# Expert code folded into the probability, shorter threshold search, and the experts' second bias moved from TensorE to VectorE

## The chip, the cores and the metric

One Trainium2 chip, one of its cores. The time is the device time of one execution in microseconds (us), as the median of several executions. The profile is one further execution recorded by the hardware profiler; all rows are read from it. Engines: TensorE (PE, with its weight loads PEld), VectorE (DVE), ScalarE (ACT), GpSimd (POOL) and SyncE (SP), which here issues most DMAs.

## What is computed

64 images of 3 x 224 x 224 are cut into 196 patches each; a shifted patch embedding (layer norm over 3840 terms, then a product to 192 columns), a class token in front (197 tokens per image, 12608 in all), one attention block with 12 heads, and a switch layer of 8 experts with limited capacity. The last part decides the change:

```python
capacity = int(1.25 * N / E)                       # 1970 tokens per expert
probs = softmax(xf @ switch_w + switch_b); prob_max = max(probs); routes = argmax(probs)
# in each expert only the `capacity` tokens of highest prob_max are kept
h = gelu(buf @ w1[e] + b1[e]); o = h @ w2[e] + b2[e]
out = where(keep, o, xf) * prob_max
```

All of it is float32; the kernel splits float32 numbers into two float16 halves ("high" and "low") and adds products of the halves.

## The kernel before

It has four stages. Each engine has its own program, written in order by hand, and waits on semaphores; no scheduler moves anything.

**Start.** SyncE issues the loads in a fixed order: small constants, the patch weights `wr` in eight pieces (`embedding(k)`), with the pixels of the first image `xb` between the fourth and the fifth piece, then the other weights. ScalarE scales the first shift of each piece (`first_shift`, L504), VectorE adds the other four shifts (L999), both piece by piece; then the columns are centred (L1007) and split (L511, L1013), and TensorE makes the first embedding product (L757).

**Images.** A software pipeline over 64 images, 5 images deep. Its last step scatters one record per token (192 values, mean, reciprocal deviation, probability, token number) into a DRAM table sorted by expert, with GpSimd's indirect DMA (L461), and notes the probability and the expert's code of each token in `pall`.

**Plan.** `early_done` is a barrier: every engine waits until PE, DVE, ACT and POOL have drained; POOL drains after its last scatter has landed. Probabilities and codes go through DRAM (`pflat`) into `eb`, where each expert has 16 rows of 788 tokens. VectorE masks them to one expert's own (`pe_e`, L1620), counts, and finds the capacity's threshold by halving an interval 29 times (`STEPS`): one count over 788 values (L1625), one small product on TensorE that adds the 16 rows (L1532), four small VectorE operations. After it come ties, the cut and a table (to L1697). Meanwhile SyncE loads the experts' weights, two experts ahead (`weights(e)`, buffers `f1`, `f2`); it also writes pad records behind the end of each expert's region (L1383, L1385) before the third expert's loads. ScalarE makes the high halves (L1485 to L1488), GpSimd the low ones (`lows(e)`, L1425 to L1431); L1429 and L1487 are for the first bias, which is loaded into a row of `f1`.

**Tiles.** 57 tiles of 256 tokens (`PAIRS`), each of one expert, in a pipeline of 5 steps (`run_tiles`; eight steps unrolled, looped six times). In step s TensorE transposes tile s-1 (L1572), makes the first product of tile s-2 (L1580, 30 matmuls) and the second of tile s-3 (two halves; each begins with a product of ones and the bias `b2s`, L1592, and then has 18 matmuls, L1596). ScalarE: gelu (L1495) and high half (L1500), three times; between the first and the second pair the high half of the normalised tile s (L1508, L1509), between the second and the third the copy of the transposed tile (L1516). VectorE in step s: the output rows of tile s-4 (`orow`, L1714), the normalised tile s (`xn4`, L1721), low halves of the hidden values (`hl`, L1705, three times, with L1729 for tile s before the third), and `base` of tile s (L1736). GpSimd works out which tokens are kept (L1450 to L1465) and scatters the output (L1471). On TensorE and SyncE a register is loaded from a table (`value_load`) to pick the expert or the row.

Of the kernel before, what the change touches and what calls it, by code (L numbers as in the profile page):

```python
# [16 lines left out]
P = 128  # L17
IMAGES, SIDE, PATCH, CH = 64, 14, 16, 3
PATCHES = SIDE * SIDE
# [10 lines left out]
REC = 196  # L30
# [13 lines left out]
STEPS = 29  # L44
# [6 lines left out]
K_FIRST, K_CODE, K_REGION, K_EXPERT, K_PAD, N_CONST3 = 656, 657, 658, 659, 660, 661  # L51


def after(*steps):

    done, total = {}, 0
    for s in steps:
# [7 lines left out]
PLAN = after("onef", "one788", "pe_e", "n_cnt", "n_e", "ntile", "dn", "end", "tails", "start", "sel_a", "vrow", "sel", ("vals", 2), ("rows", 2),  # L65
             "g_cnt", "tie", "tied", "room", "lim", "cut_cnt", "val_lo", "cut", "vals_all", "tables")
SUMS = after("n", "end", "tail", "rows", "g", "before", "cut", "table")
# [30 lines left out]
def build(nc, xt, wraw, graw, braw, tokb, cls, wqkv, bqkv, wout, bout, wsw, bsw, w1, b1, w2, b2, consts, consts3, out):  # L98
    ctx = ExitStack()
    with ctx:  # L100
# [10 lines left out]
        prow = sb("prow", [IMAGES, 2, TOK])  # L111
# [21 lines left out]
        rec = sb("rec", [P, 2, 2, REC])  # L133
# [42 lines left out]
        idx = sb("idx", [P, 2, 2], U32)  # L176
        tokn = sb("tokn", [P, 2])
        records = nc.dram_tensor("records", (DUMMY + PT, REC), F32).ap()
        pflat = nc.dram_tensor("pflat", (2, IMAGES, TOK), F32).ap()
# [8 lines left out]
        c3 = sb("c3", [P, N_CONST3])  # L188
        onef = sb("onef", [P, P])
        cols = {n: sb(n, [P, 1]) for n in ("cnt", "n_e", "ntile", "end", "start", "vrow", "lo", "stepc", "cand", "below", "room", "lim", "cutc")}  # L190
        dn = sb("dn", [P, EXPERTS])
        tails = sb("tails", [P, EXPERTS], U32)
# [8 lines left out]
        f1 = sb("f1", [P, 2, 3, FF])  # L201
# [4 lines left out]
        b2s = sb("b2s", [P, EXPERTS, D], F16)  # L206

        xn4 = sb("xn4", [P, 2, 2, D])
# [8 lines left out]

        area = counting = ctx.enter_context(ExitStack())
        eb = sb("eb", [P, 2, CHUNK])
        pe_e = sb("pe_e", [P, CHUNK])  # L220
        scr = sb("scr", [P, CHUNK])
        tie = sb("tie", [P, CHUNK])
        tied = sb("tied", [P, CHUNK])
        one788 = sb("one788", [P, CHUNK])
        counting.close()
        area = ctx
        xr = sb("xr", [P, 8, 2, REC])
# [41 lines left out]
        def _(sp):  # L269
# [12 lines left out]
            sp.dma_start(xb[:, 0, :, 0:PATCHES], xt[0:1, :, :, :].rearrange("g p k t -> (g p) k t")).then_inc(S["x_in0"], 16)  # L282
            for k in range(KT // 2, KT):
                embedding(k)
            sp.dma_start(brow0[:, :], tokb.partition_broadcast(P)).then_inc(S["tb_in"], 16)
# [16 lines left out]
            sp.dma_start(cst[:, C_COS:C_MULT], consts[:, C_COS:C_MULT]).then_inc(S["cs_in"], 16)  # L302
            def image_in(s, p, half):
# [193 lines left out]
        def _(act):  # L497
            act.wait_ge(S["g_in"], 32)
# [22 lines left out]
            def step(s, p, half):  # L521
                (a, b, m, c, d), (on_a, on_b, on_m, on_c, on_d) = images_of(s)
                if starts(s):
                    for k in range(KT // 2):
                        first_shift(k)
                    act.wait_ge(S["zero"], 3)
                    act.wait_ge(S["x_in0"], 16)
                    act.activation(xs[:, 0, :, 0:PATCHES], xb[:, 0, :, 0:PATCHES], ACT.Copy).then_inc(S["xs_hi"], 1)
                    for k in range(KT // 2, KT):
                        first_shift(k)  # L530
                    act.activation(xsq[:, :, 0:PATCHES], xb[:, 0, :, 0:PATCHES], ACT.Square).then_inc(S["sq"], 1)
                    act.wait_ge(S["mem"], 1)
                    embedding_high()
                    return
# [446 lines left out]
        def _(dve):  # L981
# [19 lines left out]
            dve.wait_ge(S["xs_hi"], 1)  # L1001
            dve.tensor_tensor(xs[:, 1, 0:KT // 2, 0:PATCHES], xb[:, 0, 0:KT // 2, 0:PATCHES], xs[:, 0, 0:KT // 2, 0:PATCHES], ALU.subtract).then_inc(S["xs_lo0"], 1)
# [6 lines left out]
            for k in range(2):  # L1009
# [4 lines left out]
                                         op0=ALU.mult, op1=ALU.subtract).then_inc(S["prep"], 1)  # L1014
            dve.wait_ge(S["prep_ps"], PREP_PS["bw"])
            dve.wait_ge(S["tb_in"], 16)
# [314 lines left out]
        def early_done(eng):  # L1331

            eng.wait_ge(S["early"], 4)
# [18 lines left out]
        def _(sp):  # L1352
            sp.wait_ge(S["prow"], 6)
            sp.dma_start(pflat.rearrange("a i n -> i a n"), prow[:, :, :]).then_inc(S["pf_out"], 16)
            early_done(sp)
            sp.dma_start(c3[:, :], consts3).then_inc(S["c3_in"], 16)
            sp.wait_ge(S["pf_out"], 16)
            for e in range(EXPERTS):
                sp.dma_start(eb[16 * e:16 * e + 16, :, :], pflat.rearrange("a i n -> a (i n)").rearrange("a (c n) -> c a n", c=16)).then_inc(S["eb_in"], 16)  # L1359
            sp.wait_ge(S["f_zero"], 2)  # L1360
            for r in (0, 32):
                sp.dma_start(fb2[r:r + 1, :, :], b2.rearrange("(a e) d -> a e d", a=1)).then_inc(S["b2_in"], 16)

            def weights(e):
                q = e % 2
                wait(sp, S["f_hi"], 4 * (e - 1))
                wait(sp, S["f_lo"], 4 * (e - 1))
# [3 lines left out]
                for r in (64, 96):  # L1371
                    sp.dma_start(f1[r:r + 1, q, 2, :], b1[e:e + 1, :]).then_inc(S[f"f_in{q}"], 16)
                sp.dma_start(f2[:, q, :, :], w2[e].rearrange("(f p) d -> p f d", p=P)).then_inc(S[f"f_in{q}"], 16)
            weights(0)
            weights(1)
            sp.wait_ge(S["padrec"], 1)
            for t in range(2):
                sp.dma_start(records[DUMMY + t * P:DUMMY + (t + 1) * P, :], padrec[:, :]).then_inc(S["pad_out"], 16)
            for q in range(2):
                sp.wait_ge(S[f"sc_done{q}"], 16 * IMAGES)  # L1380
            sp.wait_ge(S["plan"], PLAN["tails"])
            for e in range(EXPERTS):
                end = sp.value_load(tails[0:1, e:e + 1], min_val=0, max_val=DUMMY - PT)  # L1383
                for t in range(2):
                    sp.dma_start(records[bass.ds(end + t * P, P), :], padrec[:, :]).then_inc(S["tail_out"], 16)  # L1385
# [464 lines left out]
```

## Time and profile before

| | us |
|---|---|
| median of 3 runs | 1874.04 (1870.83 to 1877.27) |
| the profiled execution, its own time | 1873.62 |
| its span in the profile | 1871.8 |
| PE busy | 1648.6 (88%) |
| DVE busy | 1447.6 (77%) |
| ACT busy | 1280.3 (68%) |
| POOL busy | 1351.6 (72%) |

The shares are averages over four stages with different limits. In the 40 slices of the page PE is at 9 tenths from the fifth slice to the 29th and again from the 33rd to the 39th; it falls to 1 tenth in two slices around 1400 us, which is the plan. So the question of every edit is in which stage it lies and what ends last there.

### The profile page before, as it was taken

The numbers are of one execution on the slowest core, as the hardware profiler recorded it, in microseconds if no ns is written. First come the engines' busy times: TensorE is split into PE (matmuls) and PEld (weight loads), VectorE is DVE, ScalarE is ACT, GpSimd is POOL, SyncE is SP. The second block draws the span as 40 slices with busy tenths as digits, with TensorE's granted clock in tenths as the row PEclk, the third lists the DMA queues.
The fourth block names the chain that finished last, engine by engine and source line by source line (L and its number), as shares of the span: only waits on it lengthen the run. The fifth ranks groups of instructions, "written<-read, shape, count | busy, mean of one in ns | idle before, by whom it ended". The sixth has DMA issues, their size and how long they took to land. (4 is left out here: it accounts for less than half of the span.)

```text
span 1871.8 us, 64783 instructions
## 1 busy us (share of the span) xinstructions
PE 1648.6 (88%) x19502; PEld 1276.6 (68%) x19503; DVE 1447.6 (77%) x4070; ACT 1280.3 (68%) x2417; POOL 1351.6 (72%) x2419
## 2 busy tenths in 40 slices
PE   6689999999999999999999999998622799999998
PEld 5566766767667676676766767666312689999997
DVE  5578888888888888888888888887467566666664
ACT  2477777777777777777777777775323666777774
POOL 5557777777777777777777777774258677777775
PEclk8799999999999999999999999998655899999999
DMA  6223222232222322223122232210074121111110
GB/s 142 57 49 77 54 63 67 54 75 52 64 66 54 75 52 65 65 55 75 52 66 64 56 74 52 67 47 26 9 188 123 53 58 53 56 52 52 52 56 21
DMA packets 132746, 118.78 MB, mean 63 GB/s; under 512 B 11600, under 2 KB 126143, under 8 KB 132683
## 3 DMA queue, kind: packets, MB, share of 16 engines
q1 hardware_dynamic: 121067, 98.38, 21.7%
q0 software_dynamic: 11616, 19.61, 3.1%
q8 instruction: 34, 0.56, 0.1%
q14 instruction: 29, 0.24, 0.0%
HBM read 86.81 MB, written 35.59 MB: 65 GB/s over the span
## 5 line engine op out<-in xcount | busy, mean ns | idle before, releaser
L1120 DVE TENSOR_REDUCE mx<-ps 128x4 f32<-128x788 f32 x384 | 374.6, 976 | 32.3 <-PE ps L865 19.0
L574 ACT ACTIVATE pt<-ps 128x788 f32<-128x788 f32 x384 | 317.9, 828 | 86.4 <-PE ps L785 86.0
L757 PE MATMUL ps<-wfs,xs 121*128 121x193 f16 x3072 | 307.4, 251 | 3.1 <-ACT t L562 1.9
L757 PEld LDWEIGHTS ps<-wfs,xs 121*128 121x128 f16 x3072 | 253.9, 99 | 34.2 <-issue 32.5
L1705 DVE TENSOR_TENSOR hl<-hf,hh 128x512 f16<-128x512 f32 x171 | 119.1, 696 | 147.5 <-ACT hh L1500 147.5
L1580 PE MATMUL ps<-xt,w1s 128*128 128x256 f16 x1710 | 198.6, 275 | 2.2 <-issue 2.2
L1471 POOL DMA_INDIRECT out_dram<-orow,xr x114 | 150.2, 1318 | 65.2 <-issue 51.6
L731 PE MATMUL ps<-wst,t 128*128 128x384 f16 (+1 forms) x1280 | 192.7, 289 | 3.7 <-DVE rb L1127 3.4
L800 PE MATMUL ps<-pt,va 128*32 128x197 f32 (+1 forms) x3072 | 170.2, 339 | 19.8 <-ACT pt L574 19.8
L785 PE MATMUL ps<-q2t,kms 64*128 64x197 f16 x1536 | 133.5, 251 | 56.9 <-ACT pt L574 54.1
L1580 PEld LDWEIGHTS ps<-xt,w1s 128*128 x1710 | 164.9, 98 | 23.9 <-issue 3.6
L1596 PE MATMUL ps<-w2s,hh 128*128 x1368 | 180.7, 247 | 0.0
L1495 ACT ACTIVATE hf<-ps 128x512 f32<-128x512 f32 x171 | 100.3, 587 | 108.5 <-PE ps L1580 108.5
L1596 PE MATMUL ps<-w2s,hl 128*128 x684 | 168.5, 246 | 0.0
L738 PE MATMUL ps<-idh,qks 128*128 128x128 f16 (+1 forms) x2304 | 165.5, 210 | 2.5 <-DVE hx L1100 1.4
L461 POOL DMA_INDIRECT records<-rec,idx x128 | 133.1, 1040 | 35.4 <-issue 32.1
L738 PEld LDWEIGHTS ps<-idh,qks 128*128 128x128 f16 (+1 forms) x2304 | 121.3, 99 | 49.0 <-issue 28.6
L432 POOL TENSOR_TENSOR qks<-qk,qks 128x192 f16<-128x192 f32 x256 | 135.8, 551 | 7.9 <-ACT qks L604 7.9
L785 PEld LDWEIGHTS ps<-q2t,kms 64*128 64x128 f16 x1536 | 48.4, 94 | 135.2 <-issue 76.9
L865 PE MATMUL ps<-kms,qt 64*128 64x197 f16 x1536 | 132.6, 250 | 6.9 <-DVE mx L1120 5.5
L1596 PEld LDWEIGHTS ps<-w2s,hh 128*128 128x128 f16 x1368 | 126.3, 97 | 9.4
L604 ACT ACTIVATE qks<-qk 128x384 f16<-128x384 f32 x128 | 66.4, 519 | 94.5 <-DVE qk L1137 94.5
(249 smaller groups left out, 4144.5 us busy)
## 6 DMA issues: line engine op xcount, KB each, us to landing
xb<-in_xt_dram SPq DMA_DIRECT2D x64, 741.1 KB
xr<-records SPq DMA_DIRECT2D x57, 196.0 KB, 2.4
hp<-hx SPq DMA_DIRECT2D x64, 96.0 KB
hr<-hp SPq DMA_DIRECT2D x64, 96.0 KB
f<-in_L_ffn_w_dram SPq DMA_DIRECT2D x8, 576.0 KB
hp<-hx SPq DMA_DIRECT2D x64, 51.0 KB
hr<-hp SPq DMA_DIRECT2D x64, 51.0 KB
f<-in_L_ffn_w_dram SPq DMA_DIRECT2D x8, 384.0 KB
```

Of the source, the lines that this page charges most:

```text
L432: pool.tensor_tensor(qks[:, 1 - p, t, HEADS * w:HEADS * (w + 1), 1 + w, :], src[:, w, :, :], hi[:, w, :, :], ALU.subtract).then_inc(S["qk_ ...
L461: pool.indirect_dma_start(records, bass.IndirectOffsetOnAxis(ap=idx[:, p, t:t + 1], axis=0), rec[:, p, t, :], None, bounds_check=EXPERTS * ...
L574: act.activation(pt[:, :, 2 * u:2 * u + 2, :].rearrange("p k c n -> p c k n"), ps[:, 2:4, 0:2 * TOK].rearrange("p c (k n) -> p c k n", k=2 ...
L731: last = pe.matmul(o, t1[:, q, a, t * P:(t + 1) * P], wst[:, w, c:c + n], start=(i == 0), stop=(i == 4))
L738: last = pe.transpose(half[:, i, t * P:t * P + n], qks[0:n, q, t, h:h + 2, :, :].rearrange("p h s r -> p (h s r)"), idh[0:n, 0:n])
L757: last = pe.matmul(ps[:, 6, t * 256:t * 256 + D + 1], xs[:, a, k, t * P:(t + 1) * P], wfs[:, w, k, :], start=(k == 0 and j == 0), stop=(k ...
L785: last = pe.matmul(ps[:, 2 + i, kt * TOK:(kt + 1) * TOK], kms[r, 1 - p, u, kt * P:(kt + 1) * P], q2t[r, u, 0:TOK], start=True, stop=True)
L800: last = pe.matmul(ps[32 * i:32 * i + 32, 5, 0:TOK], va[0:n, 1 - p, kt, 4 * g + i, :], pt[0:n, kt, 4 * g + i, :], start=(kt == 0), stop=(k ...
L1120: dve.tensor_reduce(mx[:, :, 2 * u:2 * u + 2].rearrange("p q i -> p i q"), ps[:, 0:2, 0:2 * TOK].rearrange("p i (q n) -> p i q n", q=2), A ...
L1471: pool.indirect_dma_start(out, bass.IndirectOffsetOnAxis(ap=xr[:, o, t, REC - 1:REC].bitcast(U32), axis=0), orow[:, p, t, :], None, bounds ...
L1580: last = pe.matmul(ps[:, 1 + 3 * p + f // 2, (f % 2) * PT:(f % 2 + 1) * PT], w1s[:, bass.ds(e, 1), w * FF + f * P:w * FF + (f + 1) * P], x ...
L1596: last = pe.matmul(y, a[:, 1 - p, at:at + P], w2s[:, bass.ds(e, 1), (2 * f + w) * D:(2 * f + w + 1) * D], start=False, stop=(f == FT - 1 a ...
```

## The change

1. **Start.** The pixels of the first image come after all eight weight pieces, as two DMAs of 9 and 112 rows. ScalarE runs one tiny activation first, so that its table load precedes the weights, does all eight first shifts, then the pixels; their squares come after the weights' high halves. VectorE's low half of the pixels comes after the low halves of the weights. `c3` (constants of the plan) and the first bias `b1c` are loaded here.
2. **Barrier.** GpSimd no longer drains or waits for its scatters before `early_done`; the barrier is PE, DVE, ACT and the 128 notes in `pall`.
3. **Probability and code as one number.** VectorE multiplies each probability by 16 to the power of the code (`bits`, `again`), laid out so that 12 small products with the identity on TensorE bring it into the expert's 16 rows in PSUM; the DRAM trip through `pflat` and `eb` goes. `pe_e` is made in two halves by a comparison against 16^(8-e).
4. **Search.** 5 counts against fixed powers (`power`, 788 values each) fix the power of two; 23 halvings follow instead of 29. The first of the five counts replaces the count of the expert's tokens.
5. **Experts' weights.** The first bias is split once for all experts and brought into `w1s` by two DMAs; L1429 and L1487 and the two bias DMAs per expert go. The 16 pad DMAs move to ScalarE's queue, ahead of the third expert's high halves.
6. **Before the tiles.** Normalising and splitting tiles 0 and 1, and transposing tile 0, go in among the steps behind the search. TensorE and SyncE wait for `rows` instead of `tables` and `cut_cnt`. GpSimd's kept-token work of a tile comes three steps later.
7. **Second bias.** The two products of `b2s` per tile go. `fb2` holds the bias of every expert in all 128 rows (one broadcast DMA), and VectorE adds keep x bias to `base` with two more operations per tile, after a register load that picks the expert. `base` of tile s-3 is made in step s (before: of tile s).

```diff
-STEPS = 29
+STEPS, POWERS = 23, 5
         def early_done(eng):
-            eng.wait_ge(S["early"], 4)
+            eng.wait_ge(S["early"], 3)
+            eng.wait_ge(S["pall"], 2 * IMAGES)
...
+            dve.tensor_scalar(bits[:, :, :], pall[:, 1, :, :], float(4 << 23), float(127 << 23), ALU.mult, ALU.add).then_inc(S["plan"], 1)
+            for t in range(2):
+                dve.tensor_tensor(again[:, t, :, :].rearrange("p i (e c) -> p i e c", e=EXPERTS), spread(pall[:, 0, t, :]),
+                                  spread(bits[:, t, :].bitcast(F32)), ALU.mult).then_inc(S["plan"], 1)
...
+            for i in range(4):
+                row = ps[:, i // 2, TOK * (i % 2):TOK * (i % 2 + 1)]
+                pe.matmul(row[:, 1:1 + P], again[:, 0, i, :], ident, start=True, stop=True)
+                pe.matmul(row[:, 1 + P:TOK], again[0:REST, 1, i, :], ident[0:REST, 0:REST], start=True, stop=True)
+                pe.matmul(row[:, 0:1], again[0:REST + 1, 1, i, :], ident[0:REST + 1, REST:REST + 1], start=True, stop=True).then_inc(S["pt_ps"], 1)
...
                         y = ps[:, 7, t * D:(t + 1) * D]
-                        pe.matmul(y, oneh[:, :], b2s[:, bass.ds(e, 1), :], start=True, stop=False)
...
-                if within(s, 0):
-                    dve.wait_ge(S["kept"], 9 * s + 9)
-                    dve.wait_ge(S["xn4"], 2 * (s + 1))
+                if within(s, 3):
+                    x = xr[:, (r + 5) % 8, :, :]
+                    dve.wait_ge(S["kept"], 9 * (s - 3) + 9)
                     for t in range(2):
-                        dve.scalar_tensor_tensor(out=base[:, r % 4, t, :], in0=xn4[:, p, t, :], scalar=keepp[:, r % 4, 1, t:t + 1], in1=x[:, t, 0:D],
-                                                 op0=ALU.mult, op1=ALU.add)
+                        dve.scalar_tensor_tensor(out=base[:, (r + 1) % 4, t, :], in0=xn4[:, (r + 1) % 4, t, :], scalar=keepp[:, (r + 1) % 4, 1, t:t + 1], in1=x[:, t, 0:D],
+                                                 op0=ALU.mult, op1=ALU.add).then_inc(S["based"], 1)
+                    e = dve.value_load(expt[0:1, bass.ds(s - 3, 1)], min_val=0, max_val=EXPERTS - 1)
+                    for t in range(2):
+                        dve.wait_ge(S["based"], 4 * (s - 3) + 1 + t)
+                        dve.scalar_tensor_tensor(out=base[:, (r + 1) % 4, t, :], in0=fb2[:, bass.ds(e, 1), :].rearrange("p e d -> p (e d)"),
+                                                 scalar=keepp[:, (r + 1) % 4, 0, t:t + 1], in1=base[:, (r + 1) % 4, t, :],
+                                                 op0=ALU.mult, op1=ALU.add).then_inc(S["based"], 1)
```

VectorE in the tile loop before, from the third low half of one step to the first of the next (`xn` is the normalised tile, `base` the part of the output that needs no expert):

```order
L1705 TENSOR_TENSOR hl<-hf,hh 128x512 [waits y_ps,hh]
L1733 ISA
L1736 SCALAR_TENSOR_TENSOR base<-xn,keepp,xr 128x192 [waits xn4,kept]
L1736 SCALAR_TENSOR_TENSOR base<-xn,keepp,xr 128x192
L1714 SCALAR_TENSOR_TENSOR orow<-ps,keepp,base 128x192 [waits y_out6,y_ps]
L1714 SCALAR_TENSOR_TENSOR orow<-ps,keepp,base 128x192
L1721 TENSOR_SCALAR xn<-xr 128x192 [waits x_lo,x_hi,x4_in4]
L1721 TENSOR_SCALAR xn<-xr 128x192
```

The same place on VectorE now:

```order
L1754 TENSOR_TENSOR hl<-hf,hh 128x512 [waits y_ps,hh]
L1777 ISA
L1779 SCALAR_TENSOR_TENSOR base<-xn,keepp,xr 128x192 [waits kept]
L1779 SCALAR_TENSOR_TENSOR base<-xn,keepp,xr 128x192
L1781 REGISTER_ALU
L1781 TENSOR_LOAD expt
L1781 ISA x2
L1783 REGISTER_ALU
L1784 ISA [waits based]
L1784 SCALAR_TENSOR_TENSOR base<-fb,keepp,base 128x192
L1783 REGISTER_ALU
L1784 SCALAR_TENSOR_TENSOR base<-fb,keepp,base 128x192 [waits based]
```

A register load and two operations of 128x192 stand between `base` and what follows, which is `orow` and `xn` as before.

ScalarE at the start before (`wf` are the summed patch weights, `xs` and `xsq` the first image's pixels and their squares, `wfs` the weights' high halves):

```order
L504 ACTIVATE wf<-wr,gb 121x192 [waits w_in3]
L528 ACTIVATE xs<-xb 121x8x196 [waits x_in0,zero]
L504 ACTIVATE wf<-wr,gb 121x192 [waits w_in4]
L504 ACTIVATE wf<-wr,gb 121x192 [waits w_in5]
L504 ACTIVATE wf<-wr,gb 121x192 [waits w_in6]
L504 ACTIVATE wf<-wr,gb 121x192 [waits w_in7]
L531 ACTIVATE xsq<-xb 121x8x196
L511 ACTIVATE wfs<-wf 121x772 [waits prep,mem]
```

and now:

```order
L512 ACTIVATE wf<-wr,gb 121x192 [waits w_in3]
L512 ACTIVATE wf<-wr,gb 121x192 [waits w_in4]
L512 ACTIVATE wf<-wr,gb 121x192 [waits w_in5]
L512 ACTIVATE wf<-wr,gb 121x192 [waits w_in6]
L512 ACTIVATE wf<-wr,gb 121x192 [waits w_in7]
L537 ACTIVATE xs<-xb 121x8x196 [waits x_in0,tb_in,zero]
L519 ACTIVATE wfs<-wf 121x772 [waits prep,mem]
L519 ACTIVATE wfs<-wf 121x772 [waits prep]
L540 ACTIVATE xsq<-xb 121x8x196
```

The four later weight pieces no longer stand behind the pixels, and the squares stand behind the weights' halves.

## Rows read from the trace of the kernel before

**Rows 1.** Chain of waits: start us, length us, engine, tile, line, count.
```profile
1477.21 3.27 PE ps L1580 x30
1480.56 1.49 PE ps L1596 x18
...
1484.06 3.27 PE ps L1580 x30
...
1853.30 3.27 PE ps L1580 x30
```

**Rows 2.** Timeline, tile loop: start, length, engine, line, operation, [idle <- releaser].
```profile
1553.40 0.72 DVE L1705 TENSOR_TENSOR hl<-hf,hh 128x512 f16<-128x512 f32 x1 [0.90 <-ACT hh L1500]
1554.05 0.74 DVE L1736 SCALAR_TENSOR_TENSOR base<-xn,keepp,xr 128x192 f32<-128x192 f32 x2
1554.71 0.73 DVE L1714 SCALAR_TENSOR_TENSOR orow<-ps,keepp,base 128x192 f32<-128x192 f32 x2
1555.36 0.66 DVE L1721 TENSOR_SCALAR xn<-xr 128x192 f32<-128x192 f32 x2
...
1556.36 0.51 ACT L1508 ACTIVATE st<-xn 128x384 f16<-128x384 f32 x1
...
1559.63 0.63 ACT L1500 ACTIVATE hh<-hf 128x512 f16<-128x512 f32 x1
```

**Rows 3.** Timeline of ScalarE, VectorE and TensorE at the start.
```profile
8.80 1.28 ACT L504 ACT_TABLE_LOAD   x1 [8.80 <-DMA wr<-in_wr_dram]
...
20.14 1.51 ACT L528 ACTIVATE xs<-xb 121x1568 f16<-121x1568 f32 x1 [6.62 <-DMA xb<-in_xt_dram]
...
22.10 10.40 DVE L999 SCALAR_TENSOR_TENSOR wf<-wr,gb,wf 97x192 f32<-97x192 f32 x16 [4.54 <-ACT wf L504]
...
25.73 0.45 ACT L504 ACTIVATE wf<-wr,gb 121x192 f32<-121x192 f32 x1 [0.92 <-DMA wr<-in_wr_dram]
...
36.30 6.02 PE L757 MATMUL ps<-wfs,xs 121*128 121x193 f16 x48 [0.22 <-DVE wfs L1013]
```

**Rows 4.** Timeline of VectorE through the plan.
```profile
1361.20 0.17 DVE L1609 MEMSET onef<- 128x128 f32 x1 [4.48 <-POOLq L1405]
...
1369.76 1.04 DVE L1620 SCALAR_TENSOR_TENSOR pe_e<-eb,c 128x788 f32<-128x788 f32 x1 [7.54 <-DMA eb<-pflat]
...
1376.40 1.02 DVE L1625 TENSOR_SCALAR_CACHE_REDUCE scr<-pe_e,cand 128x788 f32<-128x788 f32 x1
...
1439.56 1.03 DVE L1625 TENSOR_SCALAR_CACHE_REDUCE scr<-pe_e,lo 128x788 f32<-128x788 f32 x1
...
1450.42 0.28 DVE L1697 COPY tct<-ps 128x114 f32<-128x114 f32 x1 [0.86 <-PE ps L1532]
```

**Rows 5.** Timeline of TensorE: a float32 product in the plan, the first tile.
```profile
1371.96 0.56 PE L1532 MATMUL ps<-cnt,c 128*128 128x1 f32 x2 [15.75 <-DVE scr L1625]
...
1462.22 5.71 PE L1580 MATMUL ps<-xt,w1s 128*128 128x256 f16 x30
```

**Rows 6.** Timeline of GpSimd: low halves of the experts' weights.
```profile
1401.81 1.64 POOL L1425 TENSOR_TENSOR w1s<-f,w1s 128x768 f16<-128x768 f32 x1 [8.03 <-ACT w2s L1488]
...
1405.23 1.64 POOL L1429 TENSOR_TENSOR w1s<-f,w1s 32x768 f16<-32x768 f32 x1
...
1438.83 1.64 POOL L1425 TENSOR_TENSOR w1s<-f,w1s 128x768 f16<-128x768 f32 x1 [3.47 <-ACT w2s L1488]
...
1453.01 2.36 POOL L1431 TENSOR_TENSOR w2s<-f,w2s 128x1152 f16<-128x1152 f32 x1
```

**Rows 7.** Timeline of SyncE's queue: the 16 pad DMAs with their register loads.
```profile
1376.66 12.25 SPq L1385 DMA_DIRECT2D records<-padrec  x16
```

**Rows 8.** Chain of waits: one register load on SyncE, in two pieces.
```profile
1377.60 0.28 SPq L1383
1377.91 0.16 SPq L1383
```

**Rows 9.** Who waited for whom, 1470 to 1860 us: total, times, longest.
```profile
PE ps L1580 <- issue: 2.2, 7, 0.4
```

More of the change, by code:

```diff
@@ L61, in after @@
     return done
-PLAN = after("onef", "one788", "pe_e", "n_cnt", "n_e", "ntile", "dn", "end", "tails", "start", "sel_a", "vrow", "sel", ("vals", 2), ("rows", 2),
-             "g_cnt", "tie", "tied", "room", "lim", "cut_cnt", "val_lo", "cut", "vals_all", "tables")
-SUMS = after("n", "end", "tail", "rows", "g", "before", "cut", "table")
+PLAN = after("bits", ("again", 2), "onef", ("pe_e", 2), "b1_lo", "n_cnt", "power1", "n_e", "ntile", "dn", "power2", "end", "tails", "start", "sel_a", "vrow", "sel", ("vals", 2), "power3", "power4", "flags",
+             ("rows", 2),
+             "g_cnt", "tie", "tied", "room", "lim", "cut_cnt", "lo_prob", "val_lo", "cut", "vals_all", "tables")
+SUMS = after("n", "end", "tail", "rows", "powers", "g", "before", "cut", "table")
 PREP = after("wz", "ones", "near", "std1", "idh", "trih", "code", "mult", *[(f"fold{k}", SHIFTS - 1) for k in range(KT)], "centre0", "centre1", "low0", "low1",
@@ L185, in build @@
         area = ctx
-        c3 = sb("c3", [P, N_CONST3])
         onef = sb("onef", [P, P])
-        cols = {n: sb(n, [P, 1]) for n in ("cnt", "n_e", "ntile", "end", "start", "vrow", "lo", "stepc", "cand", "below", "room", "lim", "cutc")}
+        cols = {n: sb(n, [P, 1]) for n in ("cnt", "n_e", "ntile", "end", "start", "vrow", "lo", "stepc", "cand", "below", "room", "lim", "cutc", "prob")}
         dn = sb("dn", [P, EXPERTS])
+        powers = sb("powers", [P, POWERS])
+        flags = sb("flags", [P, POWERS])
         tails = sb("tails", [P, EXPERTS], U32)
@@ L1375, in _ @@
             weights(1)
+            sp.wait_ge(S["plan"], PLAN["b1_lo"])
+            sp.dma_start(bflat.rearrange("s (p n) -> p s n", p=P), b1s[:, :, :]).then_inc(S["b1_out"], 16)
+            sp.wait_ge(S["b1_out"], 16)
+            sp.wait_ge(S["f_zero"], 2)
+            for i, r in enumerate((64, 96)):
+                sp.dma_start(w1s[r:r + 1, :, 3 * FF:4 * FF], bflat[i:i + 1, :].rearrange("a (e n) -> a e n", e=EXPERTS)).then_inc(S["b1_back"], 16)
             sp.wait_ge(S["padrec"], 1)
@@ L1378, in _ @@
                 sp.dma_start(records[DUMMY + t * P:DUMMY + (t + 1) * P, :], padrec[:, :]).then_inc(S["pad_out"], 16)
[L1379 to L1385, printed above, removed]
             for e in range(2, EXPERTS):
                 weights(e)
+            sp.dma_start(fb2[:, :, :].rearrange("p e d -> p (e d)"), b2.rearrange("e d -> (e d)").partition_broadcast(P)).then_inc(S["b2_in"], 16)
             sp.wait_ge(S["tail_out"], 32 * EXPERTS)
             sp.wait_ge(S["pad_out"], 32)
-            sp.wait_ge(S["plan"], PLAN["cut_cnt"])
+            sp.wait_ge(S["plan"], PLAN["rows"])
             def step(s, p, r, q):
@@ L1542, in _ @@
             total(ps[:, 5, 0:2 * PAIRS], onef[:, :], vals[:, 0:2, :].rearrange("p a n -> p (a n)"), "sums")
+            pe.wait_ge(S["plan"], PLAN["power4"])
+            total(ps[:, 4, 9:9 + POWERS], block_sum, powers[:, :], "sums")
             for n in range(STEPS):
@@ L1625, in count, with power @@
                 dve.tensor_scalar(scr[:, 0:n], src, bound, None, op, ALU.add, accum_out=C[acc]).then_inc(S[name], 1)
-            count(pe_e[:, :], 0.0, ALU.is_gt, "cnt", "plan")
+            def power(j, scratch_read):
+                dve.wait_ge(S["plan"], PLAN[scratch_read])
+                dve.tensor_scalar(scr[:, :], pe_e[:, :], c3[:, K_BOUND + j:K_BOUND + j + 1], None, ALU.is_ge, ALU.add, accum_out=powers[:, j:j + 1]).then_inc(S["plan"], 1)
+            power(0, "pe_e")
+            power(1, "n_cnt")
             dve.wait_ge(S["sums"], SUMS["n"])
@@ L1715, in step @@
                                                  in1=base[:, r % 4, t, :], op0=ALU.mult, op1=ALU.add).then_inc(S["fin"], 1)
-                if within(s, 0):
-                    dve.wait_ge(S[f"x4_in{r}"], 16 * (q + 1))
-                    wait(dve, S["x_hi"], 2 * (s - 1))
-                    wait(dve, S["x_lo"], s - 1)
-                    for t in range(2):
-                        dve.tensor_scalar(xn4[:, p, t, :], x[:, t, 0:D], x[:, t, D:D + 1], x[:, t, D + 1:D + 2], ALU.subtract, ALU.mult).then_inc(S["xn4"], 1)
+                if within(s, 0) and not ahead:
+                    normed(s, p, r, q)
                 if within(s, 2):
```

261 lines of the change are left out of this document (144 added, 117 removed).

## The prediction

> **What bounds the kernel now.** I read the 40 slices of the page first: they split the run into a start, the images, a plan in which TensorE is nearly idle, and the tiles. Then the chain of waits, stage by stage, and the timelines where it changes engine. In the tiles the chain is TensorE alone: one first product follows the other after 6.85 us [rows 1], so TensorE sets the pace there. In the plan two chains run side by side. One is VectorE's search, from its release at the barrier to the table at 1450.42 [rows 4]; the other the experts' weights, whose last low half ends on GpSimd at 1453.01 + 2.36 = 1455.4 [rows 6]. The first tile's product starts at 1462.22 [rows 5]. At the start the chain goes through the loads, the folding of the weights and the first embedding product at 36.30 [rows 3]. The images are bound by TensorE and the change doesn't touch their steps, so what is won at the start is carried through to the plan.
>
> **Start: 5.5 us won.** ScalarE sits idle for 6.62 us until the pixels are there at 20.14; only then does it take the last four weight pieces, the last at 25.73, and VectorE folds them from 22.10 to 32.50 [rows 3]. With the pixels last, these four pieces come up to 6.6 us earlier, and 1.28 us of table load leaves ScalarE's path [rows 3]. VectorE's 16 folds of the second half took 10.40 us, stretched by waits for pieces and by GpSimd's work on the pixels, which now comes later; the sum would be up to 7.9 us. But the pixels' high half (1.51 us) and VectorE's low half of them now stand between the last weights and the product. I take 5.5, with 3 and 7.5 as ends. The squares are later too; GpSimd's sums from them are needed only after the 6.02 us of the product, which cover them. `c3` and the bias add DMA traffic ahead of the second image's pixels, and I count nothing for it: ScalarE takes those only after the embedding product.
>
> **Plan, the search.** The release at 1361.20 waited 4.48 us for GpSimd's drain, and the masked probabilities waited another 7.54 us for the trip through DRAM [rows 4]. VectorE had been done at 1361.20 - 4.48 = 1356.7 [rows 4], and about 1.6 us ahead of that was for the trip through DRAM, so its new work starts at about 1355.1: two multiplications of about 0.7 us each, as an operation over 512 elements takes 0.72 [rows 2], then 12 float32 products on TensorE at 0.5 to 0.56 us each [rows 5], about 6 us, and a copy and a comparison per half. `pe_e` would be done at about 1364.0, against 1369.76 + 1.04 = 1370.8: 6.8 us earlier. The planning then takes on four more counts at 1.1 us (the first of the five replaces one that was there) and about 1 us of small operations; one count hides in VectorE's waits for TensorE. So the search starts 6.8 - 4.2 = 2.6 us earlier. One halving takes (1439.56 - 1376.40)/29 = 2.18 us [rows 4]; six fewer save 13.1 us. Behind the search 1450.42 - 1439.56 = 10.9 us [rows 4] grow by about 2.6 us, the work of tiles 0 and 1 that was done before the first product anyway. The table then stands at 1450.4 - 2.6 - 13.1 + 2.6 = 1437.3, and the first product can start there, since transposing tile 0 and its copy are already done: 25 us before 1462.2.
>
> **Plan, the weights.** Would they be late instead? Before, expert 2's low halves started at 1401.81 and two experts (both buffers) took (1438.83 - 1401.81)/2 = 18.5 us, so that the last ended at 1455.4, 53.6 us after 1401.81 [rows 6]. L1429 goes, 1.64 us and a gap, 1.7 per expert on GpSimd; so does some of ScalarE's work and of the issue. Counting GpSimd's alone: two rounds of 16.8 and a last pair 3.4 shorter (16.5 to 13.1), 46.7 us; with the rest about 43. The start: the loads are issued right behind a barrier that opens about 4 us earlier, and behind nothing else; I estimate the first two experts' high halves done at 1372. Then the pad DMAs, 12.25 us [rows 7], hold ScalarE until 1384, while expert 2 is loaded; with 3 us of high halves its low halves start at 1387. The last end is then 1430 to 1434, shortly before the table at 1437. So the search still bounds the plan, and 25 us are won; 20 if the products or the late weights come dear, 28 if GpSimd, done by then, no longer slows VectorE.
>
> **Tiles.** TensorE loses two products that occupy 0.08 us each (1480.56 less 1477.21 + 3.27) [rows 1]: 6.85 becomes 6.69 us; taken alone, 57 x 0.16 = 9 us won. But a second ring is almost as long. VectorE's third low half releases, in program order, `base`, `orow` and `xn`: from 1553.40 to 1555.36 + 0.66 = 1556.02, 2.62 us. `xn` releases ScalarE's high half of it, and behind that stand, in order, gelu, high half, copy, gelu and the third high half: from 1556.36 to 1559.63 + 0.63 = 1560.26, 3.90 us. That releases the next third low half [rows 2]. With 0.07 for two handovers the ring takes 6.59 us against 6.85: 0.26 us of slack, which is the time that ScalarE is late at 1556.36. The change lengthens just this ring: two more operations of the form of L1736, 0.66 to 0.68 us start to start [rows 2], and about 0.1 because `orow` now waits for the operation ahead of it. 6.59 + 0.78 = 7.37 us. So **VectorE and ScalarE become the bound**, and a tile takes 7.37 us though TensorE has less to do. ScalarE's and VectorE's busy time stay well below that; it is their order that binds.
>
> From the third tile to the last there are 54 intervals, 1853.30 - 1477.21 = 376.1 us [rows 1], 6.2 more than 54 x 6.85; I read the 6.2 as the loop's ends on TensorE, which now has over 0.6 us to spare per tile, so they go. 54 x 7.37 = 398.0, less 1.5 for the last steps, where no `xn` is made: 396.5, or 20.4 us lost.
>
> **The register load** on VectorE is what no row shows. On SyncE, which has nothing to hide it, one takes 0.28 + 0.16 = 0.44 us [rows 8]. TensorE does one per tile before L1580 and waited for issue there only seven times in 57 tiles, 2.2 us in all [rows 9]. Bounds: 0 and 0.44 us per tile, so 0 and 24 us. The load needs only the table of experts and stands behind operations that wait long; VectorE is idle for 0.90 us before the third low half, in which its program can be read ahead, as TensorE's is. I take 0.
>
> The Trainium skill, "DMA: Bandwidth & Descriptors", section "Latency and other measured facts", gives a floor of about 600 ns for such a load: seen in full it would be 54 x 0.6 = 32 us more, an estimate. The same skill, "Advanced Engine Details and Errata", section "Sequencer and Instruction Queues", says that VectorE has a queue of 8 instructions and that a control instruction runs while engine instructions are queued, which would hide it. The rows lie between the two: 0.44 seen on SyncE, nothing on TensorE.
>
> **Sum** against the profiled execution, 1873.6 us (0.4 below the median of the runs): - 5.5 - 25 + 20.4 = - 10.1, so **1863.5 us**, 0.5% faster.
>
> **Rivals.**
> (a) The register load shows in full: 1863.5 + 24 = 1887, slower. Its place is between `base` and the bias; it decides from 0.30 us per tile on ((1879.7 - 1863.5)/54). For it: the loads on SyncE. Against: TensorE's rows. Chance 0.13.
> (b) It shows in part, 0.1 to 0.3 us: 1869 to 1880. Chance 0.15.
> (c) The ring doesn't close: if ScalarE or VectorE has play that I don't see, TensorE keeps the pace at 6.69 us. 54 x 6.69 and the loop's ends are 367.5, 8.6 us won in place of 20.4 lost: 1834.5. Against it: the 0.26 us of slack are seen from both sides. Chance 0.09.
> (d) The start and the plan bring half: a late tail, slow products, or weights that become last. 1863.5 + 15 = 1878. Chance 0.08.
> (e) The forecast, 1855 to 1870. Chance 0.55.
>
> A measurement of this kernel can tell about 0.3% (5.6 us) from no change: faster is below 1868.4, slower above 1879.7. Of (e) 0.49 lie below; with (c) and a little of (b) that is 0.59. Same: 0.06 of (e), 0.14 of (b), 0.05 of (d), 0.25. Slower: (a) and 0.03 of (d), 0.16. The range 1850 to 1886 holds (e), (b) and (d) and the bounds of the start and the plan; it leaves out (c) and most of (a), 2 in 10.
>
> **What would show it.** Start: the first embedding product at about 31 us. Plan: TensorE's idle slices shorter by some 25 us; 23 counts spaced 2.18 us; the last weight low half before the table. Tiles: first products spaced 7.3 to 7.5 us, TensorE idle about 0.6 us before the transposes (waiting for VectorE's low half of the tile), ScalarE idle before the high half of `xn`, VectorE's two new operations directly behind `base` without a gap. A gap of 0.4 us there means (a). Spacing of 6.7 us means (c). If the first product comes earlier or later than 1432 (1437 less the start's 5.5), the plan's terms are wrong; if the spacing differs, the ring is.

## The result and the profile after

The changed kernel took 1867.99 us (median of 7 runs, 1866.51 to 1871.83) against 1874.64 us (7 runs): a ratio of 0.9966, 95% interval 0.9953 to 0.9978, so 0.34% faster. Forecast were 1863.5 us, in a range from 1850 to 1886. Its profiled execution took 1866.99 us with a span of 1865.2; the span of before was 1871.8. So the trace shows 6.6 us less, where the sum said 10.1. By stage, from the two traces:

| | before | after | gain | forecast |
|---|---|---|---|---|
| first embedding product | 36.30 | 30.07 | 6.2 | 5.5 |
| last operation of the images on VectorE | 1354.87 | 1348.82 | 6.05 | 5.5 |
| table of thresholds copied | 1450.42 | 1431.13 | | |
| first product of the first tile | 1462.22 | 1432.30 | 23.9 in the plan | 25 |
| from there to the end of the span | 409.6 | 432.9 | -23.3 | -20.4 |

Each column comes from a single execution. The kernels of this study that kept the new start had the last operation of the images between 1347.67 and 1350.88 us, so a stage read from one trace is good to about 1.5 us either way, and sums that close to a tenth do so partly by luck. The spacing of the tiles is much steadier: 7.396 to 7.409 us on average in the kernels with the same tile program.

TensorE in the 40 slices of the page of the changed kernel; the low stretch is the plan, in slices 29 to 31:

```profile
PE   6789999999999999999999999998634999999997
```

**Start**, timeline of ScalarE, VectorE and TensorE of the changed kernel (start, length, engine, line, operation, [idle before <- releaser]), against [rows 3]:

```profile
11.13 11.94 DVE L1006 SCALAR_TENSOR_TENSOR wf<-wr,gb,wf 97x192 f32<-97x192 f32 x28 [0.34 <-ACT wf L512]
...
20.01 0.46 ACT L512 ACTIVATE wf<-wr,gb 121x192 f32<-121x192 f32 x1 [0.98 <-DMA wr<-in_wr_dram]
...
23.76 1.51 ACT L537 ACTIVATE xs<-xb 121x1568 f16<-121x1568 f32 x1 [3.29 <-DMA xb<-in_xt_dram]
...
28.95 0.97 DVE L1021 TENSOR_TENSOR xs<-xb,xs 121x784 f16<-121x784 f32 x1
```

The last weight piece comes at 20.01 instead of 25.73, and VectorE's 28 folds run without a break at 0.43 us each. Behind them stands the pixels' low half, as costed.

**Plan**, timeline of VectorE, against [rows 4]; the barrier, the second half of `pe_e`, the first halving and what stands behind the last:

```profile
1351.45 0.17 DVE L1616 MEMSET onef<- 128x128 f32 x1 [0.28 <-DVEq L1614]
...
1357.16 0.63 DVE L1643 SCALAR_TENSOR_TENSOR pe_e<-ps,c,tied 128x394 f32<-128x394 f32 x1 [1.82 <-ACT tied L1466]
...
1367.89 1.03 DVE L1650 TENSOR_SCALAR_CACHE_REDUCE scr<-pe_e,cand 128x788 f32<-128x788 f32 x1
...
1418.09 1.03 DVE L1650 TENSOR_SCALAR_CACHE_REDUCE scr<-pe_e,lo 128x788 f32<-128x788 f32 x1
...
1419.95 3.11 DVE L1722 TENSOR_TENSOR_SCAN tied<-onef,scr 128x788 f32<-128x788 f32 x1
1422.99 4.06 DVE L1627 TENSOR_SCALAR xn<-xr 128x192 f32<-128x192 f32 x2
...
1431.13 0.28 DVE L1746 COPY tct<-ps 128x114 f32<-128x114 f32 x1 [0.40 <-PE ps L1531]
```

The wait for GpSimd's drain (4.48 us) is 0.28 us now, that for the trip through DRAM is gone, and 23 halvings take 1418.09 - 1367.89 = 50.2 us, 2.18 each. Look at the two `xn` operations: 4.06 us together, 0.66 in the tiles. The low halves of the weights run beside them on GpSimd (against [rows 6]):

```profile
1421.49 3.00 POOL L1418 TENSOR_TENSOR w1s<-f,w1s 64x768 f16<-64x768 f32 x1
1424.57 2.36 POOL L1420 TENSOR_TENSOR w2s<-f,w2s 128x1152 f16<-128x1152 f32 x1
```

L1418 takes 3.00 us there and 1.63 elsewhere: both engines are slowed while they run side by side. ScalarE and TensorE around the table and the first product, which is not in [rows 5]:

```profile
1430.16 1.00 ACT L1512 ACTIVATE xt<-ps 128x1024 f16<-128x1024 f16 x1
...
1430.31 0.78 PE L1531 MATMUL ps<-vals,onef 128*128 128x114 f32 x2 [0.30 <-DVE vals L1743]
...
1431.31 1.01 PE L1564 MATMUL ps<-idh,st 128*128 128x128 f16 x8 [0.22 <-ACT xt L1512]
...
1432.30 1.03 PE L1585 MATMUL ps<-xt,w1s 128*128 128x256 f16 x4
```

ScalarE's copy of the transposed tile 0 (L1512) stands behind its high half of tile 1 and ends only at 1431.16. It releases eight transposes of tile 1, and these stand between the table and the product. The granted clock was 0.50 there (1431.3 to 1434 us), and the transposes take 1.01 us where they take 0.46 in the tiles at a granted clock of 1.00.

**Tiles**, chain of waits (start, length, engine, tile, line, count), against [rows 1]:

```profile
1602.82 3.46 PE ps L1585 x30
1606.28 3.08 PE ps L1600 x36
1609.36 0.46 PE ps L1564 x8
1609.82 0.37 issue
1610.18 3.47 PE ps L1585 x30
```

First products now follow each other after 7.36 us here and 7.40 on average; TensorE stands still in between. The ring itself, timeline of ScalarE and VectorE (against [rows 2]):

```profile
1528.09 0.73 DVE L1754 TENSOR_TENSOR hl<-hf,hh 128x512 f16<-128x512 f32 x1 [0.90 <-ACT hh L1496]
...
1528.74 0.73 DVE L1779 SCALAR_TENSOR_TENSOR base<-xn,keepp,xr 128x192 f32<-128x192 f32 x2
...
1529.40 0.74 DVE L1784 SCALAR_TENSOR_TENSOR base<-fb,keepp,base 128x192 f32<-128x192 f32 x2
...
1530.17 0.74 DVE L1764 SCALAR_TENSOR_TENSOR orow<-ps,keepp,base 128x192 f32<-128x192 f32 x2
...
1530.83 0.66 DVE L1627 TENSOR_SCALAR xn<-xr 128x192 f32<-128x192 f32 x2
...
1531.52 0.52 ACT L1504 ACTIVATE st<-xn 128x384 f16<-128x384 f32 x1 [0.49 <-DVE xn L1627]
...
1534.82 0.63 ACT L1496 ACTIVATE hh<-hf 128x512 f16<-128x512 f32 x1
...
1535.48 0.73 DVE L1754 TENSOR_TENSOR hl<-hf,hh 128x512 f16<-128x512 f32 x1 [0.90 <-ACT hh L1496]
```

From one third low half to the next it is 7.39 us without a hole: base, the new pair (L1784), `orow` (0.77 behind it instead of 0.66), `xn`, then ScalarE's row of seven. ScalarE now waits for `xn` in each tile, and TensorE ahead of the hidden product (who waited for whom, 1470 to 1850 us: total, times, longest):

```profile
ACT st L1504 <- DVE xn L1627: 27.3, 50, 0.7
...
PE ps L1585 <- issue: 18.2, 50, 0.5
```

### The profile page after: what moved, and what is told of

It is laid out like the page before. It is cut to its first block and busy times, and to the rows that moved or that the text cites. A ratio compares the mean times of both kernels' runs of the same rounds, so it can differ in the third digit from the quotient of the medians.

```text
span 1865.2 us, 64991 instructions
## 1 busy us (share of the span) xinstructions
PE 1652.5 (89%) x19398; PEld 1255.2 (67%) x19399; DVE 1474.9 (79%) x4151; ACT 1278.8 (69%) x2412; POOL 1319.3 (71%) x2408
## 5 line engine op out<-in xcount | busy, mean ns | idle before, releaser
L1456 POOL DMA_INDIRECT out_dram<-orow,xr x114 | 125.6, 1102 | 121.3 <-DVE orow L1764 99.4
L1585 PEld LDWEIGHTS ps<-xt,w1s 128*128 x1710 | 159.6, 98 | 53.6 <-issue 28.9
L1600 PE MATMUL ps<-w2s,hh 128*128 x1368 | 177.9, 247 | 1.5 <-DVE orow L1764 1.5
L1600 PE MATMUL ps<-w2s,hl 128*128 x684 | 168.3, 246 | 0.0
L1600 PEld LDWEIGHTS ps<-w2s,hh 128*128 128x128 f16 x1368 | 127.0, 97 | 22.7 <-issue 5.8
```

Source lines behind the costliest of these rows:

```text
L1585: last = pe.matmul(ps[:, 1 + 3 * p + f // 2, (f % 2) * PT:(f % 2 + 1) * PT], w1s[:, bass.ds(e, 1), w * FF + f * P:w * FF + (f + 1) * P], x ...
L1600: last = pe.matmul(y, a[:, 1 - p, at:at + P], w2s[:, bass.ds(e, 1), (2 * f + w) * D:(2 * f + w + 1) * D], start=(f == 0 and i == 0), stop= ...
```

## The experiments

Four theories were tried: that the ring of VectorE and ScalarE is what costs 23 us in the tiles, that the register load costs nothing, what each part of the plan and the start brought, and why the plan gave 23.9 instead of 25. Ratios are to the kernel before, measured on the same chip; the changed kernel's is 0.9966. 0.001 is 1.9 us.

### Is it the ring?

**bias_on_tensor** puts the bias back on TensorE:

```diff
-                    e = dve.value_load(expt[0:1, bass.ds(s - 3, 1)], ...)
-                    for t in range(2):
-                        dve.scalar_tensor_tensor(out=base[...], in0=fb2[:, bass.ds(e, 1), :]..., ...)
...
+                        pe.matmul(y, oneh[:, :], b2s[:, bass.ds(e, 1), :], start=True, stop=False)
```

> The changed kernel with one part undone: the second bias is added by TensorE again (two products per tile, the bias as two half-precision rows), and VectorE has neither the two operations per tile nor the register load; base stays three tiles behind. Ring theory: the ring of VectorE and ScalarE is back at about 6.6 us, TensorE sets the pace again at 6.85 us per tile instead of 7.39, 54 x 0.54 = 29 us less than the changed kernel: 1839 us, plan and start as there (2 us either way for the bias's preparation among the weights). Rival: the tiles are slow because base and GpSimd's masks were moved three tiles back; then the spacing stays above 7.2 us and the time above 1860 us.

Measured: 1845.38 us, ratio 0.9857 (0.9842 to 0.9872), 20 us less than the changed kernel by the ratios; the spans of the two profiled executions differ by 24.1. The mean spacing of first products is 6.96 us, that of before to the hundredth. The base moved by three tiles costs nothing. The forecast of 1839 was too low since it took 6.85 us for every step: inside the loop most steps take 6.86 to 6.96 us, but two of eight, at the loop's ends, take 7.4 and 7.1, and the same was so before.

**xn_ahead** keeps VectorE's work and changes its order:

```diff
                 if within(s, 0) and not ahead:
                     normed(s, p, r, q)
+                if within(s, 3):
+                    ... base and second bias of tile s - 3 ...
                 if within(s, 2):
                     low(0)
...
                     low(2)
-                if within(s, 3):
-                    ... base and second bias of tile s - 3 ...
```

> The changed kernel, but VectorE takes base and the second bias of a tile behind xn of the next one and not ahead of orow; nothing else changes. Ring theory: base and bias (1.34 us) leave the stretch from the third low half to xn, the ring is about 6.1 us, and TensorE sets the pace at 6.69 us: 54 x 0.70 = 38 us less, 1830 us. Rival 1: TensorE's own pace did not fall to 6.69 but stayed at 6.85: 1839 us. Rival 2: it is not the order but VectorE's amount of work, its register load, or GpSimd's chain from orow through the writes to the masks that sets the pace: spacing stays at 7.2 us or above, the time above 1858 us.

Measured: 1836.74 us, ratio 0.9804 (0.9790 to 0.9817), 30 us less, with the same operations on every engine. Inside a pass of the loop, TensorE's chain has no wait left:

```profile
1600.21 3.27 PE ps L1585 x30
1603.48 3.06 PE ps L1600 x36
1606.55 0.45 PE ps L1564 x8
```

At the end of each pass it still shows one of 0.32 us for issue. So it is the order, and neither VectorE's amount of work, nor its register load, nor GpSimd's chain. TensorE's steps are 6.69 us ahead of the loop, as the prediction had it, but 6.74 to 6.82 inside it and 7.24 and 6.89 at its ends; the mean is 6.83.

**no_load** takes the register load away, **two_pairs** does the pair twice (the second diff):

```diff
-                    e = dve.value_load(expt[0:1, bass.ds(s - 3, 1)], ...)
...
-                        ... in0=fb2[:, bass.ds(e, 1), :].rearrange("p e d -> p (e d)"), ...
+                        ... in0=fb2[:, 0, :], ...
```

```diff
+                    for t in range(2):
+                        dve.wait_ge(S["based"], 6 * (s - 3) + 3 + t)
+                        dve.scalar_tensor_tensor(out=base[...], in0=fb2[:, bass.ds(e, 1), :]..., ...)
```

> The changed kernel, but the bias is always that of expert 0, so VectorE has no register load; the operations are the same (the bias of the other experts is left out of the result). If the load is hidden: no change, 1868 us within 2, spacing 7.39 us. If it shows in part: 5 us less for each 0.1 us per tile; if in full (0.44 us), 24 us less, 1844 us.

> The changed kernel with the two bias operations of each tile done twice (so the bias counts double in the result). Ring theory: each pair costs its 0.66 us in full and a dependent wait of up to 0.1 us: 54 x 0.66 to 0.76 = 36 to 41 us more, 1904 to 1909 us, spacing 8.05 to 8.15 us. Rival: the pair is partly covered and the pace comes from elsewhere: less than 20 us more.

Measured without the load: 1866.45 us, ratio 0.9966 (0.9954 to 0.9977), mean spacing 7.397 us as with it (7.396). The load is hidden. With two pairs: 1903.5 us, ratio 1.0168 (1.0153 to 1.0184), mean spacing 8.05 us: 0.655 per tile, the pair's bare length. The dependent wait is paid once, between the last pair and `orow` (0.86 us from start to start), not per pair:

```profile
1529.17 0.73 DVE L1789 SCALAR_TENSOR_TENSOR base<-fb,keepp,base 128x192 f32<-128x192 f32 x2
1530.03 0.74 DVE L1764 SCALAR_TENSOR_TENSOR orow<-ps,keepp,base 128x192 f32<-128x192 f32 x2
```

### Start, drain, halvings

**start_back** takes back the order of loads and of ScalarE's and VectorE's steps at the start:

```diff
-                    for k in range(KT):
+                    for k in range(KT // 2):
                         first_shift(k)
...
                     act.activation(xs[...], xb[...], ACT.Copy).then_inc(S["xs_hi"], 1)
+                    for k in range(KT // 2, KT):
+                        first_shift(k)
```

> The changed kernel with the start put back: the pixels come between the two halves of the weight pieces, ScalarE and VectorE take them there, the early table load is gone. If the start's gain is carried through the images: first embedding product at 36.3 us and 6 us more than the changed kernel, 1874 us. Rival: the images give most of it back (GpSimd's sums from the squares are later too): 2 us more or less.

Measured: 1873.03 us, ratio 0.9999 (0.9989 to 1.0008): 6.2 us more. By the medians the start's gain is carried through the images. The two traces alone would not settle it: they show 7.2 us at the first embedding product (37.25) and 4.8 at the end of the images (1353.62).

**drain_back** gives the barrier GpSimd's drain again:

```diff
-            eng.wait_ge(S["early"], 3)
+            eng.wait_ge(S["early"], 4)
...
+            pool.drain().then_inc(S["early"], 1)
```

> The changed kernel with GpSimd's drain back in the barrier. Theory: the drain releases about 4.5 us behind VectorE's last operation of the images, near 1355.2 us where the first half of pe_e now starts at 1354.7, so the 12 products cover it: 0.5 to 1 us more from the search, and the weights, 4 us later, end at 1431 beside the table: 1868.5 to 1870 us. Rival: the drain costs what its wait showed before: 4.5 us more, 1872.5 us.

Measured: 1868.68 us, ratio 0.9970 (0.9960 to 0.9980), 0.7 us more, which the intervals don't tell from nothing. VectorE waits for the drain again, but hardly longer than for the products (timeline of VectorE, drain_back):

```profile
1357.37 0.17 DVE L1619 MEMSET onef<- 128x128 f32 x1 [4.12 <-POOLq L1402]
...
1359.23 0.63 DVE L1646 SCALAR_TENSOR_TENSOR pe_e<-ps,c,tied 128x394 f32<-128x394 f32 x1 [0.66 <-ACT tied L1469]
```

The second half of `pe_e` starts 8.35 us behind the last operation of the images here (1350.88) and 8.34 in the changed kernel (1348.82). The weights come later, and GpSimd's last low half ends at 1432.85 instead of 1426.93, beside the table at 1434.88. Behind the search this execution is longer, 15.5 us from the last count to the table instead of 13.0: VectorE waits 1.12 us for the records of tile 0, whose load is later too, and meets GpSimd for longer. The 4.48 us of [rows 4] stood on VectorE's path before; on that of after the medians show almost nothing, since TensorE's products cover them.

**halvings29** and **halvings17** change one number:

```diff
-STEPS, POWERS = 23, 5
+STEPS, POWERS = 29, 5
```

> The changed kernel with 29 halvings (six more than it needs). If the search is the path and nothing else changes behind it: 6 x 2.18 = 13.1 us more, 1881 us. If GpSimd's last low halves are what stretches VectorE's operations behind the search (two xn operations took 4.06 us there, 0.66 in the tiles; the scan 3.11), they are over by then and the tail gets 3.4 to 4.7 us shorter: 8.4 to 9.7 us more, 1877 us. If the weights were last: less than 5 us more.

> The changed kernel with 17 halvings (the threshold is left coarser; six halvings are left out). If the search alone bounded the plan: 13.1 us less, 1855 us. By the trace the last low half of the weights ends at 1426.9 us and the first product starts at 1432.3: then the weights become last, at most 5.4 us less, 1862.5 to 1865 us.

Measured with 29: 1877.85 us, ratio 1.0022 (1.0011 to 1.0032), 10.5 us more. From the end of the images to the table it is 95.18 us against 82.31, 12.9 more, but not by halvings alone. Behind the search GpSimd is done, and no operation is stretched (timeline of VectorE, halvings29):

```profile
1434.90 1.03 DVE L1650 TENSOR_SCALAR_CACHE_REDUCE scr<-pe_e,lo 128x788 f32<-128x788 f32 x1
...
1438.36 0.65 DVE L1627 TENSOR_SCALAR xn<-xr 128x192 f32<-128x192 f32 x2
...
1443.08 0.28 DVE L1746 COPY tct<-ps 128x114 f32<-128x114 f32 x1 [0.40 <-PE ps L1531]
```

8.2 us from the last count to the table, where the changed kernel takes 13.0. That is 4.9 us given to work beside GpSimd. But this execution paid nearly as much elsewhere: from the third to the fourth of the new counts it took 8.5 us, the changed kernel 3.9, because there, too, VectorE's small operations fell beside GpSimd's low halves (same view):

```profile
1361.01 1.55 DVE L1674 TENSOR_SCALAR ended<-c,end 128x128 f32<-128x128 f32 x1
...
1362.59 1.74 DVE L1678 SCALAR_TENSOR_TENSOR sel<-c,start,ended 128x128 f32<-128x128 f32 x1
1364.37 2.33 DVE L1681 SCALAR_TENSOR_TENSOR vals<-c,vrow,sel 128x57 f32<-128x57 f32 x1
```

In the changed kernel `ended` and `sel` take 0.35 each and `vals` 1.68. 13.1 - 4.9 + 4.6 = 12.8. Over all the runs of this study that stretch took from 2.8 to 8.7 us, as the two engines happened to meet. The loads that run at the same time are not the cause: `xn` took its 4.06 us at a DMA share of 0.05, and `ended` and `sel` their 0.35 at a share of 1.07.

With 17: 1864.75 us, ratio 0.9952 (0.9935 to 0.9968), 2.6 us less instead of 13. VectorE is done with the scan at 1411.9 and then waits for the records of tile 0, whose load stands behind all weights and the bias on SyncE:

```profile
1420.65 3.50 DVE L1627 TENSOR_SCALAR xn<-xr 128x192 f32<-128x192 f32 x2 [8.76 <-DMA xr<-records]
```

The time is what was forecast, but by another cause: the records come last, not the weights, whose last low half ends at 1426.48 while the first product starts at 1430.28. So in the changed kernel the search still bounds the plan, but only 2.9 us (82.31 - 79.39) ahead of the records.

### The loop, and a faster version

The steps inside the loop pointed to a cost of the loop itself, so it was written out in both orders (**flat**, **xn_ahead_flat**), and the plan's finding was tried in **xn_ahead_pads**:

```diff
-            whole = (PAIRS - 8) // 8
-            with eng.Fori(0, whole) as i:
-                for r in range(8):
-                    step(8 * i + (8 + r), r % 2, r, i + 1)
-            for s in range(8 + 8 * whole, PAIRS + 4):
+            for s in range(PAIRS + 4):
```

```diff
-                    for n in range(EXPERTS):
+                if e in (2, 4):
+                    for n in range(2 * e - 4, 2 * e):
...
+                if e == 6:
+                    step(0, 0, 0, 0)
+                    step(1, 1, 1, 0)
                 weights(e)
```

> The changed kernel with the loop over tiles written out, so that no engine branches; order and operations are the same. The spacing of first products was 7.37 to 7.42 us in six steps of a pass of eight and 7.50 and 7.62 in two. If these two are the loop's ends, now carried by the ring instead of TensorE: 0.36 us less per pass, six passes, 2 us less, 1866 us, all steps at 7.37. If they have another cause (GpSimd, the writes): no change.

> VectorE's order as in xn_ahead, and the loop over tiles written out. In xn_ahead the steps took 6.69 us ahead of the loop, 6.75 to 6.82 in it, and 7.24 and 6.89 at each of its ends. If the loop costs all of this: 54 x 6.69 = 361.3 us where xn_ahead took 369.1, 8 us less, 1829 us. If only the branches cost: 0.6 us per pass, 4 us less, 1833 us. If straight code has a cost of its own (instructions fetched more slowly): no gain or a loss.

> xn_ahead with two moves in the plan: ScalarE issues half of the 16 pad DMAs ahead of expert 2 and half ahead of expert 4, where it waits 8.5 us for weights anyway, and SyncE loads the records of tiles 0 and 1 ahead of the weights of expert 6. Theory: the weights' chain is 6.4 us earlier, GpSimd's last low half ends near 1420.5 us, and the work behind the search no longer runs beside it: 13.0 us shrink to 8.2 to 9, 4 to 5 us less than xn_ahead, 1832 us. Rival: the stretching of VectorE's operations there has another cause: no change, 1836.5 us.

> xn_ahead with the loop written out and with the two moves in the plan. The gains lie in different stages and should add: 4 to 8 us from the loop and 4 to 5 us from the plan, 1824 to 1829 us.

| | us | ratio, interval | mean spacing, 54 steps |
|---|---|---|---|
| flat | 1866.83 | 0.9959, 0.9944 to 0.9974 | 7.37 |
| xn_ahead_flat | 1830.30 | 0.9768, 0.9752 to 0.9785 | 6.68 |
| xn_ahead_pads | 1836.84 | 0.9807, 0.9787 to 0.9826 | 6.83 |
| both | 1829.56 | 0.9763, 0.9749 to 0.9777 | 6.68 |

Written out, TensorE's steps are 6.69 us, every one from the third to the last but one (chain of xn_ahead_flat):

```profile
1606.22 3.27 PE ps L1579 x30
1609.49 2.97 PE ps L1594 x36
```

L1594, the output product, takes 2.97 us against 3.01 to 3.06 in the loop (L1600 of xn_ahead), and the ends are gone: 54 x 0.15 = 8 us by the spacing, 6.7 by the ratios. With the ring as the bound only 1.5 us of that shows (7.396 to 7.369). The chain of waits of flat goes around just this ring, VectorE's pair (L1778) included:

```profile
1616.48 0.32 DVE hl L1748
1616.83 0.19 DVEq L1775
1617.14 0.50 DVE base L1773 x2
1618.12 0.42 DVE base L1778
1618.90 0.34 DVE orow L1758
1619.24 0.66 DVE xn L1621 x2
...
1623.22 0.64 ACT hh L1490
1623.88 0.34 DVE hl L1748
```

L1775 is the register load: VectorE's sequencer takes it while the third low half (0.73 us from 1616.48) is still running. That is where it is hidden.

The move of the pad DMAs failed: 0.9807 is 0.9804 again. ScalarE had the pads issued at 1372.5, but then waited for expert 2's weights until 1376.30, so it was 3 us earlier and not 6.4; GpSimd's last low half ended at 1424.6 and still met the scan, which took 3.84 us. `xn` takes 0.64 us and isn't stretched, but in xn_ahead it was not either (0.65), so what the earlier load of the records brings is not shown; the stretch had only changed its place. **both** is the fastest of all by its median and not to be told from xn_ahead_flat: 2.4% faster than before, 2.0% faster than the changed kernel.

## Why the prediction came near, point by point

- **Start, 5.5:** 6.05 to 6.2 by the traces, 6.2 by the medians of start_back.
- **Plan up to the search, 2.6 us earlier:** from the end of the images to the first halving 19.07 us against 21.53, so 2.5. The 12 products take 5.3 us, about as estimated; the two multiplications take 1.0 us each, not 0.7.
- **The halvings, 13.1:** 2.18 us each, as [rows 4] had it.
- **The tail, 10.9 + 2.6 = 13.5:** 13.04. The size was right by luck, the reason was not: undisturbed it is 8.2 us, tile work included, and 4.9 are the stretch beside GpSimd. The prediction named that only as a chance of gain, not as a cost on the path.
- **The table at 1437.3, 25 us:** 1431.13 + 6.05 = 1437.2; that it meets to a tenth rests on the tail's luck. The step "the first product can start there, since transposing tile 0 and its copy are already done" failed: tile 0's copy ends only at 1431.16, tile 1's transposes wait for it and take another 1.01 us, and the product comes 1.17 us behind the table. That is the plan's 1.1.
- **The weights, 1430 to 1434:** 1426.93 + 6.05 = 1433.0. The prediction gave the drain no price of its own. By drain_back its going does not start the search earlier; it gives the weights their lead.
- **The ring, 7.37 us:** without the loop and the last, short step it is (397.9 - 6.44)/53 = 7.39 us (flat), 0.9 us more over all tiles. The last step gives back 0.95 and not 1.5. And of the loop's 6.2 us, which the prediction let go altogether, 1.5 stay (7.396 against 7.369). Together this is the 2.9 us by which the tiles are worse than forecast; the loop's is the largest share.
- **The register load, 0:** 0, by no_load. The row of SyncE (0.44 us, which would have been 24 us) was the wrong neighbour, that of TensorE the right one for VectorE's load. The 600 ns of the Trainium skill's "DMA: Bandwidth & Descriptors", "Latency and other measured facts", are not on the path here; the trace agrees with the Trainium skill's "Advanced Engine Details and Errata", "Sequencer and Instruction Queues", by which such an instruction runs while others are queued.
- **What would show it:** TensorE's idle time was looked for ahead of the transposes and stands behind them, 0.37 us ahead of the hidden product. Between the two stands TensorE's own register load, written in L1575 (instructions of that line from 1609 to 1610.3 us: lengths in ns, first and last start):

```profile
L1575 PEldq TENSOR_LOAD <-expt x1: 306/306/306, 1609.3 to 1609.3; - x1
L1575 PEldq SEQ_ASSERT  x1: 18/18/18, 1609.9 to 1609.9; - x1
```

  Before, the same load (L1562) ran from 1602.0 to 1602.5, while the output products still ran until 1602.71, and the hidden product followed the transposes without a gap. Now VectorE's low half of the tile (L1635) is done only at 1609.0 and so releases the transposes late; the load behind them in TensorE's program takes until 1609.9, and the product starts at 1610.18. So a load that was hidden before shows once its engine's queue runs dry. TensorE is not the bound here, so it costs nothing; no run takes this load away.

The sum: -6.05 - 23.9 + 23.3 = -6.65. The 3.4 us between that and -10.1 are the tiles' 2.9 and the plan's 1.1, less the start's 0.55.

## What to carry to other kernels

Before work is moved from the bound engine to an idle one, follow the ring that the idle engine closes with its partner, in program order, and put the moved work outside of it: here the two bias operations cost 23 us in the tiles where they stood between `base` and `orow`, and nothing once they and `base` stood behind `xn`. A wait is worth what stands next behind it, not its length: the drain's 4.48 us were worth 0.7, which is not told from nothing. And a loop's ends are only free while another engine is late: as soon as TensorE was the bound again, writing the loop out gave another 6 to 8 us.

## What the runs showed of the hardware

Operations of VectorE and GpSimd can slow each other down where they meet: `xn` x2 0.66 to 4.06 us, `sel` 0.35 to 2.47, a scan over 788 elements 1.80 to 3.84, GpSimd's L1418 1.63 to 3.00. Every operation of VectorE that was longer than usual in the plan had GpSimd busy for at least half of its time. For the scan, the one that started second was the longer one: in no_load the scan started at 1421.26, ahead of GpSimd's L1416 at 1421.52, and kept 1.80 us while L1416 took 2.98 instead of 1.64; in halvings17 and in the changed kernel GpSimd was ahead, and the scan took 3.84 and 3.11. The counts (1.03 us over 788 elements) kept their length in all runs, beside GpSimd or not. Where two engines run at loose phase, the length of a stage then depends on how they meet: 2.8 to 8.7 us from kernel to kernel for the same operations.

TensorE's steps in a loop of eight were longer than written out even where nothing was waited for: 6.74 to 6.82 us against 6.69, and 0.5 and 0.2 us more at the ends. The ends show in part as a wait for issue ahead of the hidden product; the rest lies mostly in the output products, 3.01 to 3.06 us against 2.97. Why, no run tells.
